# A decoder block on one core: the query projection moved into channel mix, and two weight matrices quantised during attention

## The diff under test

- Time mix also loads fWk and fWv in four pieces, into two of its buffers, and GpSimd splits them into the matrices of channel mix. VectorE's first write into these buffers waits for that.
- Channel mix alternates hidden units and output products within a group, two units apart, with rings of four buffers. One group behind, it makes the layer norm factors of the finished rows, turns these rows and multiplies them by Wq; two groups behind, it splits the queries and stores them. The rows of sequence 0 are loaded there.
- The projection stage is gone. Attention loads the rows of the other sequences, the values and Wo, sets the constants, and quantises W_in and W_out at sequences 3 and 6; the turned W_in is made at its end.
- The scratch of the stage prepare moves into the buffer of x1, and two semaphores there are merged.

The core of the diff (in the channel mix and attention parts only lines that are new):

```diff
 def time_mix_pass(nc, shared, dram):
...
+        pieces = [("fWk", slice(k, k + 1), raw.rearrange("p (k n) -> p k n", k=1)) for k, raw in enumerate((raw_z, raw_num))]
+        pieces += [("fWv", slice(k * HC // 2, (k + 1) * HC // 2), raw.rearrange("p (k n) -> p k n", k=HC // 2))
+                   for k, raw in enumerate((raw_z, raw_num))]
...
+                for n, (source, at, raw) in enumerate(pieces):
+                    parts = c_wk if source == "fWk" else c_wv
+                    pool.wait_ge(s[f"w_in{n % 2}"], 16 * (n // 2 + 1))
+                    pool.tensor_copy(parts[0][:, at, :], raw).then_inc(s["w_hi"], 1)
+                    pool.wait_ge(s["w_hi"], n + 1)
+                    pool.tensor_tensor(parts[1][:, at, :], raw, parts[0][:, at, :].bitcast(F32), ALU.subtract).then_inc(s["w_lo"], 1)
...
+                    if isinstance(g, int) and g == 0:
+                        dve.wait_ge(s["w_lo"], len(pieces))
                     dve.tensor_tensor(num[:], ratio[:], sequences(ps_v), ALU.mult).then_inc(s["rv"], 1)
...
 def channel_mix_pass(nc, shared, dram):
...
             @block.vector
...
+                def step(g):
+                    if within(g - 1):
+                        gates(g - 1)
+                    if within(g - 2):
+                        query_rest(g - 2)
+                    for k in range(HC + 1):
+                        if within(g):
+                            if k < HC:
+                                squared(g, k)
+                            if k > 0:
+                                low(g, k - 1)
+                        if k == 0 and within(g - 1):
+                            finish(g - 1)
+                        if k == 1 and within(g - 1):
+                            query_factors(g - 1)
+                        if k == 3 and within(g - 2):
+                            query_low(g - 2)
+                        if k == 4 and within(g - 1):
+                            query_factors_rest(g - 1)
+                        if k == 5 and within(g + 1):
+                            mix(g + 1)
+                    if within(g + 1):
+                        mixed_rest(g + 1)
+                    if within(g - 1):
+                        second_chunk(g - 1)
...
             @block.tensor
...
+                def query_transposes(g):
...
+                            last = pe.transpose(ps_t[c][:, j * P:(j + 1) * P], yhat[:, j, c * P:(c + 1) * P], ident[:])
+                        last.then_inc(s["turned"], 1)
+
+                def queries(g):
...
+                            last = pe.matmul(ps_t[co][:], w_q[:, k, co * P:(co + 1) * P], y_t[:, k, :],
+                                             start=(k == 0), stop=(k == CC - 1))
+                        last.then_inc(s["q"], 1)
...
+                def step(g):
+                    if within(g):
+                        receptance(g)
+                        for h in range(2):
+                            hidden_units(g, h)
                     if within(g + 1):
                         transposes(g + 1)
+                    if within(g):
+                        for h in range(2, HC):
+                            hidden_units(g, h)
+                            outputs(g, h - 2)
+                    if within(g - 1):
+                        query_transposes(g - 1)
+                    if within(g):
+                        for k in range(HC - 2, HC):
+                            outputs(g, k)
+                    if within(g - 1):
+                        queries(g - 1)
...
 def attention_pass(nc, shared, dram):
...
             @block.sync
...
+                load(1)
+                maxima_rows(0)
+                maxima_rows(1)
+                load(3)
+                load(4)
...
             @block.gpsimd
...
+                ones(1)
...
+                ones(2)
...
+                expand(0, 0)
...
+                ones(3)
+                ones(4)
+                for b in range(1, B):
                     expand(b, b % 2)
+                    if b in QUANTISED:
+                        quantise(*((0, ints), (1, w_out))[QUANTISED.index(b)])
...
             @block.scalar
...
+                act.dma_start(values[:], dram["values"]).then_inc(s["attention_in"], 16)
+                act.dma_start(w_o[:], dram["xWo"].rearrange("(k p) n -> p k n", p=P)).then_inc(s["attention_in"], 16)
+                act.wait_ge(s["ones"], 4)
+                load_rows(act, dram, q_pack[2], k_pack[2], 2, rows_in[2])
...
             @block.vector
...
+                    if b in QUANTISED:
+                        n = QUANTISED.index(b)
+                        scales(n, (in_back, out_back)[n])
...
             @block.tensor
...
                 weigh(B - 1, (B - 1) % 2, 1)
+                turn_weights(1)
                 output(B - 1, (B - 1) % 2)
```

More of the change, by code:

```diff
@@ L947, in project_pass @@
-        ps_t = [m.ps(f"p_ps_t{c}") for c in range(CC)]
-        ps_q = [[m.ps(f"p_ps_q{i}{c}") for c in range(CC)] for i in range(2)]
-        ps_w = [m.ps(f"p_ps_w{c}", [P, HID], BF16) for c in range(CC)]
-        s = {n: m.sem("p_" + n) for n in """w_in raw_in0 raw_in1 xhat transposed x_t0 x_t1 q q1 q_rest q2 q3
-            out0 out1 ones const ident scaled product ints turned attention_in rows_in""".split()}
+        par, xs, x1s, ident, stats = (shared[n] for n in ("par", "xs", "x1s", "ident", "stats"))
@@ new lines, in channel_mix_pass @@
+        w_k, w_v, w_r = (shared[n] for n in ("c_wk", "c_wv", "c_wr"))
+        q_pack, k_pack = shared["q_first"], shared["k_first"]
+        w_q = m.sb("c_wq", [P, CC, C])
+        k_parts = [m.sb(f"c_xk{i}", [P, CC, GN], F32R) for i in range(2)]
+        squares = [m.sb(f"c_squares{i}", [P, RING, GN], F32R) for i in range(2)]
+        small, q_small = m.sb("c_small", [P, 7, NT]), m.sb("c_q_small", [P, 7, NT])
+        rstd, shift = small[:, 5, :], small[:, 6, :]
+        q_rstd, q_shift = q_small[:, 5, :], q_small[:, 6, :]
@@ new lines, in channel_mix_pass @@
+        xhat = m.sb("c_xhat", [P, GT, C])
+        xn = m.sb("c_xn", [P, CC, GB, T + 1])
+        diff = m.sb("c_diff", [P, CC, GN])
+        xk, xr = m.sb("c_xk", [P, CC, GN]), m.sb("c_xr", [P, CC, GN])
+        square = m.sb("c_square", [P, RING, GN])
+        gated = m.sb("c_gated", [P, 2, GN])
+        yhat = m.sb("c_yhat", [P, GT, C])
+        y_t = m.sb("c_y_t", [P, CC, GN])
+        q_parts = [m.sb(f"c_q_parts{i}", [P, PARTS, CC, GN], BF16) for i in range(2)]
+        q_rest = m.sb("c_q_rest", [P, CC, GN])
@@ new lines, in channel_mix_pass, with pair, bank @@
+        ps_t, ps_r, ps_h = ([m.ps(f"c_ps_{n}{c}") for c in range(2)] for n in "trh")
+        ps_o = [m.ps(f"c_ps_o{c}", [P, 2, C]) for c in range(2)]
+        s = {n: m.sem("c_" + n) for n in """xhat transposed xn diff mixed k_hi k_lo hid relu square hi lo used r th
+            out sum gated x stats wq_in yhat turned y_t0 y_t1 q q1 q_rest q2 q3 out0 out1 ones rows_in""".split()}
+        def pair(buf, c):
+            return buf[:, c, :].rearrange("p (b t) -> p b t", b=GB)
+        def bank(buf):
+            return buf[:].rearrange("p (b t) -> p b t", b=GB)
@@ L953, in project_pass, with col, two, halves @@
+        def col(i, c):
+            return par[:, i, c:c + 1]
+        def two(buf, g, half):
+            return buf[:, g * GT + 2 * half:g * GT + 2 * half + 2, :]
+        def halves(ap):
+            return ap.rearrange("p (o c) -> p o c", o=2)
+        def tiles(g):
+            return slice(g * GT, (g + 1) * GT)
         with nc.Block() as block:
@@ new lines, in difference @@
+                def difference(g):
+                    for c in range(CC):
+                        wait(pool, s["xn"], g, CC, c)
+                        wait(pool, s["mixed"], g, 2 * CC, 2 * c + 1, back=1)
+                        pool.tensor_tensor(pair(diff, c), xn[:, c, :, 1:T + 1], xn[:, c, :, 0:T], ALU.subtract).then_inc(s["diff"], 1)
+                def step(g):
+                    for half in range(2):
+                        pool.tensor_tensor(two(xs, g, half), two(xs, g, half), two(x1s, g, half), ALU.add).then_inc(s["sum"], 1)
+                    if within(g + 1):
+                        difference(g + 1)
@@ L1020, in _ @@
+                pool.wait_ge(s["ones"], 1)
+                difference(0)
+                step(0)
+                pool.wait_ge(s["diff"], 2 * CC)
+                pool.memset(k_pack[MASK_ROW:ALL_ROWS, :, :], 1.0).then_inc(s["ones"], 1)
+                pool.wait_ge(s["ones"], 2)
+                pool.memset(q_pack[MASK_ROW:MASK_ROW + 1, :, :], 1.0).then_inc(s["ones"], 1)
+                pool.wait_ge(s["ones"], 3)
+                for g in range(1, G):
+                    step(g)
             @block.scalar
@@ new lines, in mixed_parts, with gate @@
+                def mixed_parts(g):
+                    for c in range(CC):
+                        wait(act, s["mixed"], g, 2 * CC, 2 * c)
+                        if c == 0:
```

(192 more changed lines are left out.)

542 lines of the change are left out of this document (193 added, 349 removed).

## What the kernel has to compute

```python
# channel mix, the second half of the RWKV layer
xn = layernorm(x, ln2_g, ln2_b)
xx = time_shift(xn)
xk = xn * f_tmk + xx * (1 - f_tmk)
xrr = xn * f_tmr + xx * (1 - f_tmr)
kk = jnp.square(jax.nn.relu(xk @ fWk.T))
rkv = jax.nn.sigmoid(xrr @ fWr.T) * (kk @ fWv.T)
...
# cross attention: queries from the normalised x, keys and values from the context
q = (tgt @ Wq.T).reshape(b, t, H, HD).transpose(0, 2, 1, 3)
scores = jnp.einsum('bhtd,bhsd->bhts', q, k) / np.sqrt(HD)
attn = jax.nn.softmax(jnp.where(mask, scores, -jnp.inf), axis=-1)
...
# feed-forward network: both matrices quantised to 8 bits
W_in_sim = quantize_w8_per(W_in, axis=0)
W_out_sim = quantize_w8_per(W_out, axis=1)
```

## Where the time went without the edit

| | |
|---|---|
| time, median of 3 runs | 977.34 us (976.18 to 977.9) |
| the profiled execution: its time, its span | 976.13 us, 974.3 us |
| TensorE busy (PE) | 787.0 us, 81% of the span |
| VectorE busy (DVE) | 694.0 us, 71% |
| ScalarE busy (ACT) | 551.3 us, 57% |
| GpSimd busy (POOL) | 128.5 us, 13% |

### Profiler output for the unedited kernel

The page is one execution under the profiler, slowest core; times in us unless marked ns, Lnnn a source line. Parts: engine busy times, 40 slices in busy tenths (PEclk is TensorE's granted clock), DMA queues, the critical chain, the costliest instruction groups (busy, mean ns, idle before and its releaser), DMA issues. The chain is left out here.

```text
span 974.3 us, 14880 instructions
## 1 busy us (share of the span) xinstructions
PE 787.0 (81%) x5200; PEld 600.7 (62%) x5200; DVE 694.0 (71%) x1112; ACT 551.3 (57%) x867; POOL 128.5 (13%) x100
## 2 busy tenths in 40 slices
PE   4745999999739999999995673499988984985898
PEld 3634888888528778888884331266666642442897
DVE  1372899989686768676754872677888846995797
ACT  1445999986545555445543452155555553775994
POOL 1000000000022201222205950000000002330000
PEclk9976999999869999999997787599999996997899
DMA  9520000000020000000005399859999500000012
GB/s 249 171 72 31 0 1 1 1 1 1 0 97 2 1 0 0 0 0 0 0 1 145 99 139 167 139 52 109 118 118 107 46 2 6 1 0 1 22 65 87
DMA packets 79689, 49.89 MB, mean 51 GB/s; under 512 B 30379, under 2 KB 79019, under 8 KB 79275
## 3 DMA queue, kind: packets, MB, share of 16 engines
q1 hardware_dynamic: 79635, 49.19, 32.3%
HBM read 33.37 MB, written 15.40 MB: 50 GB/s over the span
## 5 line engine op out<-in xcount | busy, mean ns | idle before, releaser
L865 PE MATMUL c_ps_h<-c_xk,c_wk 128*128 128x512 f32 x384 | 97.7, 404 | 19.0 <-DVE c_xk L804 9.6
L1255 DVE TENSOR_REDUCE a_top<-a_ps_s 128x4 f32<-128x480 f32 x128 | 78.5, 651 | 28.4 <-PE a_ps_s L1337 27.0
L865 PEld LDWEIGHTS c_ps_h<-c_xk,c_wk 128*128 128x128 f32 x384 | 69.8, 191 | 44.6 <-DVE c_square L830 20.5
L1236 ACT ACTIVATE a_probs<-a_ps_p 120x512 f32<-120x512 f32 x128 | 70.1, 590 | 42.7 <-PE a_ps_p L1351 42.5
L873 PE MATMUL c_ps_o<-c_wv,c_squares 128*128 128x256 f32 x768 | 94.2, 284 | 0.0
L873 PEld LDWEIGHTS c_ps_o<-c_wv,c_squares 128*128 128x128 f32 x768 | 92.7, 192 | 0.1
L1337 PE MATMUL a_ps_s<-k_pack,q_pack 97*128 97x120 bf16 x512 | 52.7, 232 | 33.0 <-PEq L953 19.2
L1683 PE MATMUL o_ps<-w_out,o_hi 128*128 128x256 f32 x256 | 62.9, 287 | 16.3 <-DVE o_lo L1651 16.2
L757 ACT ACTIVATE c_square<-c_ps_h 128x512 f32<-128x512 f32 x64 | 38.3, 598 | 60.9 <-PE c_ps_h L865 58.1
L1337 PEld LDWEIGHTS a_ps_s<-k_pack,q_pack 97*128 97x128 bf16 x512 | 35.9, 104 | 55.7 <-issue 30.5
L1683 PE MATMUL o_ps<-w_out,o_lo 128*128 128x256 f32 x256 | 61.8, 283 | 0.0
(11 more groups left out here) (261 smaller groups left out, 1806.9 us busy)
## 6 DMA issues: line engine op xcount, KB each, us to landing
q_pack<-q_parts SPq DMA_DIRECT2D x96, 128.0 KB, 6.4
q_parts<-p_q_parts SPq DMA_DIRECT2D x24, 256.0 KB, 6.8
k_pack<-k_parts SPq DMA_DIRECT2D x96, 60.0 KB, 6.6
xs<-in_x SPq DMA_DIRECT2D x4, 1024.0 KB, 12.9
out<-xs SPq DMA_DIRECT2D x16, 256.0 KB, 2.2
k_parts<-s_k_parts SPq DMA_DIRECT2D x6, 480.0 KB, 7.3
s_ctx<-in_ctx SPq DMA_DIRECT2D x2, 960.0 KB, 9.9
context_values<-s_values SPq DMA_DIRECT2D x2, 960.0 KB, 6.2
```

What stands on the lines that cost most here:

```text
L865: last = pe.matmul(ps_h[h % 2][:], w_k[w_part][:, k, h * P:(h + 1) * P], k_parts[x_part][:, k, :], start=(n == 0 and k == 0), stop=(n == l ...
L1236: act.activation(probs[:, p, :], ps_p[p % 2][0:S2, :], ACT.Exp, scale=HD ** -0.5).then_inc(s["probs"], 1)
L1255: dve.tensor_reduce(top[:, tile, quad * 4:quad * 4 + 4], ps_s[n % 2][:, 0:4 * S2].rearrange("p (h s) -> p h s", h=4), AX.X, ALU.max, negat ...
```

## Forecast, written ahead of the run

The prediction took TensorE to set channel mix's pace. Attention starting about 33 us sooner (100 - 38 + 4 - 33), less 26 us given back in it, made -7 us: 970 us, range 950 to 992.

## Timing with the edit

Change in run time: +4.1%.

The changed kernel takes 1017.08 us (median of 4 runs, 1016.29 to 1017.88) against 976.76 us before: 1.0406 of the time before, 95% interval 1.0373 to 1.0439. It is 40 us slower.

What follows compares the result with a forecast made beforehand.

Steps and rivals of the forecast that it cites:

- two halves of the sum: Attention starts about 33 us sooner (100 - 38 + 4 - 33); costs in attention give back 26 us; sum -7 us.
- the transfers at attention's start: At attention's start, memsets for sequences 1 and 2, then loads sharing the queues with the values: 15 us.
- memsets in series on GpSimd: Before the loads of sequences 1 and 2, each slot needs memsets of 3.5 and 1.7 us, one after another.
- the whole projection stage: Between channel mix and attention's first score: 100 us, waiting for its serial chain and stores, all removed.
- Quantising inside attention: In attention, rounding takes time on VectorE and GpSimd (7.4 us for one rounding): about 8 us.
- A group of channel mix: In channel mix, a group grows from 29.0 to 33.8 us, with VectorE close to TensorE's load.
- TensorE's additions: In seven of channel mix's eight groups, query transposes (1.04 us) and eight query products (3.60 us): 32 us.
- the other side that the prediction named: VectorE, not TensorE, paces channel mix: 37 us a group, 996 us in all; slower was given 0.3.
- The sum's 38 us: The extra time of channel mix from the added query work, with the group put at 33.8 us.
- The exposed last group: Behind channel mix's last gate, the last group's norm, transposes, products, three parts and a store: an estimated 33 us.
- Channel mix was to start 4 us sooner: Splitting the two matrices earlier lets channel mix begin some 4 us sooner.
- Turning the weights: At attention's end, the weights are turned: 3 us.

## Looking back

### Why the prediction was wrong

The forecast was 970 us, the measured time 1017: of the two halves of the sum, -33 us up to attention and +26 us in it, the first came out as -21 and the second as +62.5.

- **The main cause of the slower kernel: the transfers at attention's start.** The prediction gave 15 us for them and named memsets in series on GpSimd ahead of the loads. The start cost 41.6 us: 34.3 between the first score product and the first output product, and 7.3 in the step of 17.9 us. The mechanism was wrong too. When the loads started at once and only the mask row waited for the memsets, the time stayed (1017.8 us). What takes the time is what has to land. TensorE waited 31.7 us in attention for the last transfer of a sequence's rows, the kernel before not at all. The values (1,920 KB), Wo (256 KB) and two sequences' rows (1,132 KB each) are 4,440 KB, and nearly all of it moves in the 29 us from the first score to the second sequence's first score, at about 150 GB/s with full DMA engines; the rows of sequences 3 and 4 come behind. With two sequences' rows moved back into channel mix, the kernel took 997 us instead of 1017. With the rounding alone cut up it took 1007.5 us, and with these rows and two other transfers out of the way besides, 972.2 us, 0.9966 of before (0.9937 to 0.9995): moving the transfers was worth 35 us.

  The prediction also counted the whole projection stage as saved. Before, four sequences' rows and the values were moved beside the projection's work, and no product of attention waited for them. But the projection itself paid for part of them: its stores of the queries were issued behind the rows, and ScalarE waited 24.0 us, in three waits, for such stores before it could write the next parts. In the timeline of the kernel before, a group's last part is ready at 581.17 us, and its three stores are issued behind the 13 transfers of sequence 2's rows, of which the first and the last are shown:

```profile
579.70 1.47 DVE L1089 TENSOR_TENSOR p_q_parts<-p_q_rest,p_q_parts 128x512 bf16<-128x512 f32 x2
...
581.12 0.63 SPq L912 DMA_DIRECT2D q_pack<-q_parts  x1
...
590.85 0.97 SPq L916 DMA_DIRECT2D k_pack<-mask_add  x1
...
591.86 2.06 SPq L963 DMA_DIRECT2D q_parts<-p_q_parts  x3
```

- **Quantising inside attention** was put at 8 us, as time on VectorE and GpSimd. It cost 20.7 us (two steps of 21.4 and 20.7 us instead of 10.8 and 10.6). GpSimd works in order, and its next copy of the values stood behind the rounding. Timeline of the changed kernel:

```profile
700.15 7.10 POOL L1218 TENSOR_SCALAR a_ints<-a_raw 128x2048 bf16<-128x2048 f32 x1
...
707.21 0.74 POOL L1226 COPY v_block<-values 120x256 f32<-120x256 f32 x2
707.75 1.93 PE L1431 MATMUL a_ps_a<-a_probs,v_block 120*32 120x256 f32 x16 [5.71 <-POOL v_block L1226]
```

  TensorE idles 5.7 us, and its clock was granted at 0.50 (1.2 GHz) from 706 to 712 us: the same 16 products take 1.93 us there and 1.07 at full clock. Cut into sixteen pieces the rounding gives back 9.6 us (1007.5 us); the rest stays. VectorE's 2.3 us search for the largest values stands in the same step; whether it makes the rest was not tried.
- **A group of channel mix** was put at 33.8 us; it took 36.6 on average, and 37.5 in the five groups in which all of the query work runs. TensorE's additions were right (1.04 and 3.60 us). The misjudged term is VectorE's and ScalarE's work on the queries: the forecast gave it 0.2 us a group, and with it left out a group took 33.8 us (992.3 us in all, one run). So the other side that the prediction named, VectorE pacing channel mix at 37 us a group, did happen by its number, but this work makes only 2.8 of the 7.7 us that a group grew; the 4.9 left are near TensorE's 4.6 in size, and their cause was not separated further. The 2.8 us explain 20 us over seven groups, of which the shorter tail returned 8. The sum's 38 us are eight times 4.8, though the text speaks of seven groups (33.6 us); the seven groups grew by 54 us.
- **The exposed last group** was put at 33 us; from the last gate's end to the first score 25.2 us passed. Channel mix was to start 4 us sooner: its first product on TensorE behind the transposes starts at 283.77 instead of 286.87 us, 3.1 us sooner, and 1.1 us of that are left when the first group's gates end (316.25 instead of 317.38 us).
- **Turning the weights** at the end was put at 3 us, which none of the rows it names shows; attention's last interval grew from 5.2 to 5.8 us.

The measured terms give -21.1 + 41.6 + 20.7 + 0.6 = +41.8 us, the difference of the spans; what else changed, 0.4 us or less each, cancels. The step that failed is the 15 us for the loads at attention's start: it priced the moved loads by the few instructions ahead of them and not by the bytes that now stand in front of the first products, which cost 41.6 us. The second is the 8 us for quantising: it priced work on an in-order engine by its length and not by what queues behind it, which cost 20.7 us.

### What to carry to other kernels

When a stage is removed, list what it did on the side (loads, constants, weights) and ask where each of these lands: time that a stage hid or paid inside itself can come back in front of the next one, and then the whole stage is not saved. Price a stage's start by the bytes that must land before its second and third step, and put small transfers that the next product needs ahead of large ones that it doesn't. On an engine that works in order, cut a long piece of side work so that the short instruction that others wait for can pass between the pieces.

### What the runs showed of the hardware

Starting loads sooner on two queues brought their end forward by little when the DMA engines were full: sequence 1's rows were issued 5.3 us sooner, and sequence 2's 10.0 us sooner beside them, and sequence 1's landed 2 us sooner. From 603 to 609 us, while the values were still under way, the window shows 179 GB/s, and from 609 to 627 us, with mostly rows left, 134; rows are runs of 512 and 240 bytes. The Trainium skill ("DMA: Bandwidth & Descriptors", "Why small descriptors are slow (HBM only)") puts a fixed cost on each packet; the trace agrees in direction, 134 against 179 GB/s, but no run here changes the size of the packets alone.

A small VectorE copy can be held by a GpSimd instruction for as long as that runs. In the changed kernel's attention start the cast of 128 x 32 numbers lasted 3.30 us and ended just after GpSimd's memset did (605.39 + 3.51 = 608.90), where it takes 0.18 us otherwise:

```profile
605.39 3.51 POOL L1210 MEMSET q_pack<- 1x4096 bf16 x1
...
605.64 3.30 DVE L1310 CAST top_parts<-a_top_rest 128x32 bf16<-128x32 f32 x1
...
633.04 0.18 DVE L1310 CAST top_parts<-a_top_rest 128x32 bf16<-128x32 f32 x1
```

The Trainium skill ("SBUF — State Buffer", "Who interferes with whom") says that casts on VectorE can contend with GpSimd for a shared port and that whichever comes second waits until the first has finished; these rows agree, 3.30 against 0.18 us. In channel mix an addition of 128 x 4 numbers lasted 1.25 us while GpSimd added x1 (it takes 0.17 us in the last group, where GpSimd is idle):

```profile
363.17 1.74 POOL L787 TENSOR_TENSOR xs<-xs,x1s 128x512 f32<-128x512 f32 x1
363.68 1.25 DVE L131 TENSOR_TENSOR c_q_small<-stats 128x4 f32<-128x4 f32 x1
```
